# Clearing the sorted-token buffer in two phases: where a transformer block's zeros, constant rows and last bounds are written

## The chip, the cores and the metric

The kernel runs on one core of a Trainium2 chip. TensorE (PE) multiplies matrices, VectorE (DVE), ScalarE (ACT) and GpSimd (POOL) work on tiles, and SyncE (SP) issues most of the DMA transfers. A DMA can be issued from SP's queue or from ACT's; GpSimd issues the indirect ones. The metric is the device time of one execution in microseconds (us); lower is better.

## The reference, cut to what matters

The input is four images of 64 channels and 56 x 56 = 3136 positions. Three stages follow each other:

```python
h = tok(x)                                 # 3x3 unfold, hidden layer, sigmoid gate on the taps, projection
h = layernorm(h + attn(h, edges))          # 8 heads of 8, 3136 x 3136 scores per head, a bias per key from the edge list
h = layernorm(h + ffn(h))                  # 16 experts, top 2 per token, own layernorm inside
```

`attn` adds `col_bias[h, key]` to every score and takes a softmax over the keys. `ffn` sends each token to its two best experts of 16.

## The kernel before, in words

The work is cut into 28 chunks of 448 tokens, seven to an image (`CHUNKS = TOTAL = 28`, `NCH = 7`). Three functions run one after the other, each ended by a barrier of all engines.

`tok_phase` (lines 211 to 892) makes the tokens and what attention reads. One iteration `it` handles one chunk: PE runs five `hidden` products, five `gate` products, five `mix` products and the projection to queries and keys; ACT takes the results and computes the tanh (`gate_tanh`, L687); DVE multiplies the gated taps (`gated`, L834). Queries and keys are split in three bf16 parts: ACT writes the high part (`high_part`, L695) into `part[it % 2]`, DVE the middle part (`middle_part`, L844 to L850), GpSimd the low part (`low_part`, L424, which raises `lo_rdy`). SP's `store(it)` then issues six DMAs (L386) that copy these parts to `q_rows` and `k_rows` in HBM. There are two `part` buffers, so `high_part(it)` waits until the stores of chunk `it - 2` have landed. ACT calls `high_part(it - 1)` in iteration `it`, and behind it, in the same program order, the padding copies of the next image (`pad_pieces`, L666), which wait for that image's load (L327).

SP's queue in this phase is one list in program order. `store(it)` first issues a piece of zeros into `sorted_tokens` (L379: 128 partitions x 1840 floats = 920 KB), in every one of the 28 iterations, and only then waits for `lo_rdy`. Behind the six stores come, in certain iterations, the image loads (after chunks 4, 6, 11 and 13), the expert weights (after chunk 2, four DMAs of 512 KB), the constant rows (after chunk 4: two DMAs, L373, of 3200 KB and 3136 KB, from an input in HBM to `q_rows` and `k_rows`), and the bias rows (after chunk 26: four DMAs of 147 KB, L407). After the last chunk SP waits for the image maxima (`bown`), issues the small copy `kmax` (L411) and waits for everything it issued.

In the middle of the phase the edge list becomes the key bias: one-hots on DVE (L739, L741), their weights on GpSimd (L451), counts on PE, 25 indirect gathers of edge attributes on GpSimd (L492, iterations 16 to 21). At the end DVE forms a bound on the scores: the reduction `amax_b` (L883), `kmax` moved to other partitions by a DMA, their product (L887), a PE product, a reduction, a GpSimd all-reduce and a flag (L891) which every engine reads before it goes on.

`maximum_phase` does nothing unless the flag is set. `fused_phase` (from L1060) runs attention in 28 iterations `n`; between its matrix products it routes finished chunks to the experts. Inside an iteration four head pairs `p` follow each other; SP loads the next queries, then stores the mixed values with `store_mixed(n, p)` (L1298), then goes on to the next pair. From n = 1 on GpSimd scatters the tokens of chunk n - 1 into `sorted_tokens`; regions of that buffer belong to groups of four chunks and are used in turn, three of them (`REGION_ROWS` = 34304 rows of 64 floats each). From n = 5 on expert tiles are loaded from it. At n = 6, 13 and 20 SP also loads the keys of the next image, about 0.9 MB per pair.

Of the kernel before, what the change touches and what calls it, by code (L numbers as in the profile page):

```python
# [55 lines left out]
REGION_ROWS = EXP * REGION + TILES * P  # L56
assert TILES >= GROUP * CH * 2 // P + EXP - 1 and REGION % P == 0 and TILES % 4 == 0
# [23 lines left out]
class Core:  # L81


    def __init__(self, nc, io, out, ctx):
# [41 lines left out]
        self.d_w = scratch("expert_weights", [EXP, P, 2 * C + FF], F32)  # L126

# [6 lines left out]
def tok_phase(k):  # L134

    nc, io = k.nc, k.io
    with ExitStack() as ctx:
# [123 lines left out]
        fill_rows = k.d_x.rearrange("(p r) c -> p (r c)", p=P)  # L261
# [60 lines left out]
        with nc.Block() as block:  # L322
            @block.sync
            def _(sp):
# [10 lines left out]
                load(0, SPLIT_ROWS, HW)  # L335
# [6 lines left out]
                sp.dma_start(k.bo[:], io["L0_attn_bo"].partition_broadcast(TM)).then_inc(tok_in, 16)  # L342
                sp.wait_ge(pad_dve, 6)
# [26 lines left out]
                def constant_rows():  # L370

                    for d_rows, name, width in ((k.d_q, "c_q_rows", NP), (k.d_k, "c_k_rows", N)):
                        sp.dma_start(slots_of(d_rows)[:, :, BIAS_SLOT:SLOTS, :].rearrange("h d s n -> h d (s n)"),  # L373
                                     io[name].unsqueeze(0).to_broadcast([B * H, HD, 2 * width])).then_inc(written, 16)

                def store(it):

                    b, c = divmod(it, NCH)
                    sp.dma_start(fill_rows[:, it * FILL:it * FILL + FILL], k.zero[:].unsqueeze(1).to_broadcast(  # L379
                        [P, FILL_PARTS, FILL // FILL_PARTS])).then_inc(filled, 16)  # L380
                    sp.wait_ge(lo_rdy, it + 1)
                    for i, (d_rows, slots) in enumerate(((k.d_q, Q_SLOTS), (k.d_k, K_SLOTS))):
                        rows = d_rows[b * H:b * H + H].rearrange("h (d s) n -> (h d) s n", s=SLOTS)
                        for a, at in enumerate(slots):
                            copies = len(range(PRODUCTS)[at])
                            sp.dma_start(rows[:, at, c * CH:c * CH + CH],  # L386
                                         part[it % 2][i * C:i * C + C, a, :].unsqueeze(1).to_broadcast(
                                             [C, copies, CH])).then_inc(stored[it % 2], 16)

                for it in range(TOTAL):  # L390
# [10 lines left out]
                    if it == 4:  # L401
                        constant_rows()
                    if it == TOTAL - 2:
                        sp.wait_ge(written, 32)
                        sp.wait_ge(rowed, 4)
                        for i in range(B):
                            sp.dma_start(slots_of(k.d_k)[i * H:i * H + H, 0:3, BIAS_SLOT, :],  # L407
                                         bias_rows[:, 0:N]).then_inc(bias_out, 16)

                sp.wait_ge(bown, 1)  # L410
                sp.dma_start(kmax[:], amax_b[C:P, :]).then_inc(kmv, 16)  # L411
                for i in range(2):
                    sp.wait_ge(stored[i], STORE * (TOTAL // 2))
                sp.wait_ge(filled, 16 * CHUNKS)
# [212 lines left out]
            def _(act):  # L627
# [82 lines left out]
                high_part(TOTAL - 1)  # L710

            @block.vector
            def _(dve):
# [145 lines left out]
                for it in range(TOTAL):  # L859
# [16 lines left out]
                    if it == BIAS_AT + 1:  # L876
                        split_bias()
                middle_part(TOTAL - 1)
                take_tokens(TOTAL - 2)
                take_tokens(TOTAL - 1)  # L880

                dve.wait_ge(am_rdy, TOTAL)
                v.tensor_reduce(amax_b[:], amax[:].rearrange("p (b c) -> p b c", c=NCH), AX.X,  # L883
                                ALU.max).then_inc(bown, 1)
                dve.wait_ge(bown, 1)
# [174 lines left out]
def fused_phase(k):  # L1060
# [15 lines left out]
    with ExitStack() as ctx:  # L1076
# [83 lines left out]
        carrier = sem("wait_carrier_sp")  # L1160
# [51 lines left out]
        with nc.Block() as block:  # L1212
            @block.gpsimd
            def _(pool):
# [46 lines left out]
                for n in range(ITERS):  # L1261
                    turn = n % NCH == NCH - 1 and n // NCH + 1 < B
                    if n and n % NCH == 0:
                        next_values(n - 1, PAIRS - 1)
# [13 lines left out]
            def _(sp):  # L1278
# [70 lines left out]
                for n in range(ITERS):  # L1349
                    new_keys = n and n % NCH == 0  # L1350
                    turn = n + 1 < ITERS and (n + 1) % NCH == 0
                    for p in range(PAIRS):
# [16 lines left out]
                        if p + 1 < PAIRS:  # L1369
                            store_mixed(n, p)  # L1370
                    store_mixed(n, PAIRS - 1)
# [991 lines left out]
```

## Time and profile before

| | |
|---|---|
| median of 3 runs | 2805.29 us (2804.53 to 2807.23) |
| the profiled execution, its own time | 2805.56 us |
| its span, first to last instruction | 2803.7 us |
| busy: ACT, PE, DVE, POOL | 88%, 92%, 39%, 22% |
| `tok_phase` | from 0 to about 321 us |
| first instruction of the fused phase | 325.0 us; first exp of attention at 332.8 us |
| data moved by DMA | 210.27 MB, of which 66.35 MB before 345 us |

The busy shares are means over stages with different limits. The span is cut below into stages, and in each the reader looks for what an engine waited on last. A row of the timeline gives start, duration, engine, line and what was written from what; the bracket at its end is the idle time of the engine just before, and what ended it.

### The profile page before, as it was taken

The page shows a single profiled execution, that of the slowest core. Times are in us where ns is not written, and L with a number is a line of the kernel's source. Part 1 is how long each engine was busy: PE and PEld are TensorE (multiplying, and loading weights), DVE is VectorE, ACT ScalarE, POOL GpSimd, SP SyncE. Part 2 cuts the span into 40 slices and gives each one's busy share as a digit, 9 for nine tenths or more (in the row PEclk, how much of TensorE's full clock was granted, in tenths as well). Part 3 has the DMA queues.
Part 4 walks back from the last instruction along what each step waited for, and adds up shares of the span by engine and source line. Part 5 has one row for each costly group of instructions (what it writes and reads, how often), then busy time and mean ns, then how long its engine had stood idle before and what let it go on. Part 6 is the DMA issues. An engine that isn't in the chain of part 4 may idle for free. (4 is left out here: it accounts for less than half of the span.)

```text
span 2803.7 us, 63612 instructions
## 1 busy us (share of the span) xinstructions
PE 2572.0 (92%) x20845; PEld 808.9 (29%) x20845; DVE 1100.6 (39%) x3686; ACT 2456.7 (88%) x3272; POOL 616.0 (22%) x672
## 2 busy tenths in 40 slices
PE   7799699999999999999999999999999999999773
PEld 3344222222222222222222222222222222222352
DVE  7686302222222333333333333334333334333387
ACT  5566499999999999999999999999989999999521
POOL 5344001001111102222211222221222221122254
PEclk9899799999999999999999999999999999999755
DMA  5977600000123111222132222221232221222253
GB/s 129 266 203 179 170 25 22 27 26 30 42 59 96 52 51 54 65 57 63 52 85 70 55 60 61 56 57 53 75 83 59 60 63 43 61 55 64 73 126 73
DMA packets 263193, 210.27 MB, mean 75 GB/s; under 512 B 136296, under 2 KB 259048, under 8 KB 262344
## 3 DMA queue, kind: packets, MB, share of 16 engines
q1 hardware_dynamic: 237256, 184.16, 23.6%
q0 software_dynamic: 15136, 12.91, 2.5%
q10 hardware_dynamic: 10464, 9.01, 1.2%
q8 instruction: 175, 2.87, 0.4%
q14 instruction: 162, 1.33, 0.2%
HBM read 113.82 MB, written 100.71 MB: 77 GB/s over the span
## 5 line engine op out<-in xcount | busy, mean ns | idle before, releaser
L1543 ACT ACTIVATE probs<-p_scores 128x896 f32<-128x896 f32 x2688 | 2216.5, 1007 | 70.8 <-PE p_scores L1395 62.7
L1413 PE MATMUL p_mixed<-probs,stage_v 128*9 128x448 f32 x10752 | 1272.0, 545 | 13.4 <-DVE mixed L1584 10.9
L1395 PE MATMUL p_scores<-stage_q,stage_k 64*128 64x448 bf16 x5376 | 813.0, 358 | 48.7 <-ACT probs L1543 15.2
L1395 PEld LDWEIGHTS p_scores<-stage_q,stage_k 64*128 64x128 bf16 x5376 | 202.8, 93 | 1071.9 <-ACT probs L1543 970.9
L1255 POOL DMA_INDIRECT sorted_tokens<-x_token_major,sorted_rows x216 | 204.9, 949 | 1019.3 <-DVE sorted_rows L1722 961.8
L1761 DVE COPY tile_turned<-p_side 64x128 f32<-64x128 f32 x253 | 71.5, 283 | 669.7 <-PE p_side L1464 443.9
L1413 PEld LDWEIGHTS p_mixed<-probs,stage_v 128*9 128x9 f32 x10752 | 160.3, 88 | 349.2 <-issue 175.7
L1584 DVE COPY mixed<-p_mixed 128x448 f32<-128x448 f32 x112 | 69.6, 621 | 294.9 <-PE p_mixed L1413 294.3
L1244 POOL TENSOR_TENSOR block_out<-block_out,gamma 112x256 f32<-112x256 f32 x19 | 13.7, 722 | 652.0 <-DVE block_out L1651 652.0
L1236 POOL DMA_INDIRECT expert_rows<-sorted_tokens,sorted_rows x152 | 142.9, 940 | 59.6 <-issue 45.4
L540 PE MATMUL p_h<-gated_taps,tok_w 128*64 128x448 f32 x280 | 118.4, 559 | 7.0 <-DVE gated_taps L834 7.0
L687 ACT ACTIVATE gate_tanh<-p_s,tok_b_half 128x448 f32<-128x448 f32 x140 | 83.8, 633 | 45.9 <-DVE gated_taps L834 33.6
L518 PE MATMUL p_h<-padded_and_a_row_on,tok_w 128*64 128x448 f32 x224 | 103.6, 573 | 17.8 <-DVE padded_and_a_column_on L724 12.9
L2110 ACT ACTIVATE tile_turned<-p_scores 64x128 f32<-64x128 f32 x69 | 18.6, 271 | 108.1 <-PE p_scores L2039 58.9
L532 PE MATMUL p_s<-hidden,tok_w 64*128 64x448 f32 x280 | 83.1, 593 | 21.3 <-ACT hidden L673 19.8
L1460 PE MATMUL p_side<-tile_turned,tile_weights 65*128 65x128 f32 x506 | 100.3, 279 | 0.0
L1456 PE MATMUL p_side<-ident,tile_tokens 128*64 128x128 f32 x253 | 75.2, 297 | 27.0 <-DMA tile_weights<-expert_weights 13.5
L1600 DVE RECIPROCAL recips<-denominator_sums 64x112 f32<-64x112 f32 x108 | 90.7, 840 | 2.1
L1764 DVE TENSOR_SCALAR tile_hidden<-p_side 128x128 f32<-128x128 f32 x253 | 69.3, 274 | 46.7 <-PE p_side L1464 45.5
L1961 POOL DMA_INDIRECT expert_rows<-sorted_tokens,sorted_rows x72 | 69.7, 969 | 77.7 <-DMA sorted_tokens<-tile_outputs 42.7
L1464 PE MATMUL p_side<-tile_weights,tile_hidden 128*128 128x64 f32 x506 | 86.8, 253 | 0.0
L834 DVE SCALAR_TENSOR_TENSOR gated_taps<-gate_tanh,padded_and_a_row_on 128x448 f32<-128x448 f32 x112 | 76.5, 706 | 21.8 <-ACT gate_tanh L687 21.6
(269 smaller groups left out, 2168.2 us busy)
## 6 DMA issues: line engine op xcount, KB each, us to landing
tile_weights<-expert_weights SPq DMA_DIRECT2D x257, 128.0 KB
sorted_tokens<-zeros SPq DMA_DIRECT2D x28, 920.0 KB
mixed_rows<-mixed SPq DMA_DIRECT2D x112, 224.0 KB, 2.3
stage_q<-q_rows SPq DMA_DIRECT2D x112, 112.0 KB, 2.2
tile_tokens<-sorted_tokens SPq DMA_DIRECT2D x322, 32.0 KB
sorted_tokens<-tile_outputs SPq DMA_DIRECT2D x322, 32.0 KB
tile_weights<-expert_weights ACTq DMA_DIRECT2D x65, 128.0 KB
stage_k<-k_rows SPq DMA_DIRECT2D x16, 392.0 KB, 4.7
```

What stands on the lines that cost most here:

```text
L518: m = mm(p_h1[0:C, 0:CH], k.w1[:, s, :], window(slot_buf(b, s), c, TAPS_LO[s]), start=(s == 0), stop=(s == NSLOT - 1))
L532: mm(p_s[(NSLOT * it + s) % BANKS][:, 0:CH], k.w2[half, s, :], h1[half, :], start=True, stop=True).then_inc(s_sum, 1)
L540: m = mm(p_h[C:P, 0:CH], k.w3[:, s, :], ts[:, s, :], start=(s == 0), stop=(s == NSLOT - 1))
L687: a(th[:, i % 2, :], p_s[i % BANKS][:, 0:CH], ACT.Tanh, bias=k.b2[:, s:s + 1], scale=0.5).then_inc(th_rdy, 1)
L1236: nc.gpsimd.indirect_dma_start(yg[m % 2][:, a, t, :], None, k.d_x, bass.IndirectOffsetOnAxis(ap=pos[:, m, a, t:t + 1], axis=0)).then_inc(g ...
L1255: nc.gpsimd.indirect_dma_start(k.d_x, bass.IndirectOffsetOnAxis(ap=pos[:, j, a, t:t + 1], axis=0), k.x_tm[:, j * 4 + t, :], None).then_inc ...
L1395: m = mm(p_sc[u % AHEAD][:, h, 0:CH], kst[p][at, u * P:u * P + P], qst[p][at, :], start=True, stop=True)
L1413: m = mm(p_mx[o32:o32 + HD + 1, 0:CH], vst[p][:, h, t, :], probs[:, t % RING, h, :], start=(r == 0), stop=(r == ROUNDS - 1))
L1460: mm(p_side[:, 0:P], wt[s][0:C + 1, C:C + FF], xT[half_][:], start=True, stop=True).then_inc(side_in, 1)
L1464: mm(p_side[:, 2 * P:2 * P + C], hT[half_][:], wt[s][:, 0:C], start=True, stop=True).then_inc(side_in, 1)
L1543: a(probs[:, u % RING], p_sc[u % AHEAD][:, :, 0:CH], ACT.Exp).then_inc(e_rdy, 1)
L1600: normal(v.reciprocal(rec[:, at], dsum[:, at]))
```

## The change

1. The zeros are written by pieces of whole rows instead of columns of the buffer (`cleared_rows`; 3680 rows, the same 920 KB). Ten of them (`FIRST_FILLS`, the first region) are issued in `tok_phase`, at the odd iterations 1 to 19; the other 18 in the fused phase, behind `store_mixed` of pairs 0 to 2 in n = 0 to 5, with two waits on GpSimd and one on SP that keep scatters behind them.
2. The constant rows are issued in eight parts of one image's heads (800 or 784 KB each), one behind the stores of each even chunk from 6 to 20, instead of two DMAs behind chunk 4.
3. In the first list of SP, the load of the first image's rows 32 to 56 stands behind seven small loads instead of ahead of them.
4. `kmax` and the four bias-row DMAs are issued from ACT's queue after its last `high_part`, instead of SP's; the bias rows no longer stand ahead of the last chunk's stores.
5. DVE's reduction `amax_b` stands ahead of the last two `take_tokens` instead of behind them.

```diff
+PIECE_ROWS = FILL * P // C
+FIRST_FILLS = -(-REGION_ROWS // PIECE_ROWS)
+SECOND_FILLS = -(-2 * REGION_ROWS // PIECE_ROWS)
...
+def cleared_rows(k, piece):
+
+    rows = FILL * P // C
+    return (k.d_x[piece * rows:piece * rows + rows, :].rearrange("r c -> (r c)").rearrange("(p f) -> p f", p=P),
+            k.zero[:].unsqueeze(1).to_broadcast([P, FILL_PARTS, FILL // FILL_PARTS]))
...
-                load(0, SPLIT_ROWS, HW)
                 sp.dma_start(tgt[:], io["L0_attn_edge_index"][1].rearrange("(p c) -> p c", p=P)).then_inc(edges_in, 16)
...
                 sp.dma_start(k.bo[:], io["L0_attn_bo"].partition_broadcast(TM)).then_inc(tok_in, 16)
+                load(0, SPLIT_ROWS, HW)
...
-                def constant_rows():
-
-                    for d_rows, name, width in ((k.d_q, "c_q_rows", NP), (k.d_k, "c_k_rows", N)):
-                        sp.dma_start(slots_of(d_rows)[:, :, BIAS_SLOT:SLOTS, :].rearrange("h d s n -> h d (s n)"),
-                                     io[name].unsqueeze(0).to_broadcast([B * H, HD, 2 * width])).then_inc(written, 16)
+                def constant_rows(i):
+
+                    d_rows, name, width = ((k.d_q, "c_q_rows", NP), (k.d_k, "c_k_rows", N))[i % 2]
+                    at = slice(i // 2 * H, i // 2 * H + H)
+                    sp.dma_start(slots_of(d_rows)[at, :, BIAS_SLOT:SLOTS, :].rearrange("h d s n -> h d (s n)"),
+                                 io[name].unsqueeze(0).to_broadcast([H, HD, 2 * width])).then_inc(written, 16)
...
-                    sp.dma_start(fill_rows[:, it * FILL:it * FILL + FILL], k.zero[:].unsqueeze(1).to_broadcast(
-                        [P, FILL_PARTS, FILL // FILL_PARTS])).then_inc(filled, 16)
+                    if it % 2 == 1 and it // 2 < FIRST_FILLS:
+                        sp.dma_start(*cleared_rows(k, it // 2)).then_inc(filled, 16)
                     sp.wait_ge(lo_rdy, it + 1)
...
-                    if it == 4:
-                        constant_rows()
-                    if it == TOTAL - 2:
-                        sp.wait_ge(written, 32)
-                        sp.wait_ge(rowed, 4)
-                        for i in range(B):
-                            sp.dma_start(slots_of(k.d_k)[i * H:i * H + H, 0:3, BIAS_SLOT, :],
-                                         bias_rows[:, 0:N]).then_inc(bias_out, 16)
-
-                sp.wait_ge(bown, 1)
-                sp.dma_start(kmax[:], amax_b[C:P, :]).then_inc(kmv, 16)
+                    if it % 2 == 0 and 6 <= it < 6 + 4 * B:
+                        constant_rows((it - 6) // 2)
+
...
                 take_h(TOTAL - 1)
                 high_part(TOTAL - 1)
+                act.wait_ge(bown, 1)
+                act.dma_start(kmax[:], amax_b[C:P, :]).then_inc(kmv, 16)
+                act.wait_ge(written, 16 * 2 * B)
+                act.wait_ge(rowed, 4)
+                for i in range(B):
+                    act.dma_start(slots_of(k.d_k)[i * H:i * H + H, 0:3, BIAS_SLOT, :],
+                                  bias_rows[:, 0:N]).then_inc(bias_out, 16)
...
                 middle_part(TOTAL - 1)
-                take_tokens(TOTAL - 2)
-                take_tokens(TOTAL - 1)
-
                 dve.wait_ge(am_rdy, TOTAL)
                 v.tensor_reduce(amax_b[:], amax[:].rearrange("p (b c) -> p b c", c=NCH), AX.X,
                                 ALU.max).then_inc(bown, 1)
+                take_tokens(TOTAL - 2)
+                take_tokens(TOTAL - 1)
...
                 for n in range(ITERS):
+                    if n == GROUP + 1:
+                        pool.wait_ge(more_filled, 16 * (SECOND_FILLS - FIRST_FILLS))
+                    if n == 2 * GROUP + 1:
+                        pool.wait_ge(more_filled, 16 * (CHUNKS - FIRST_FILLS))
...
                             store_mixed(n, p)
+                            fill = FIRST_FILLS + n * 3 + p
+                            if fill == SECOND_FILLS:
+                                sp.wait_ge(more_filled, 16 * (SECOND_FILLS - FIRST_FILLS))
+                            if fill < CHUNKS:
+                                sp.dma_start(*cleared_rows(k, fill)).then_inc(more_filled, 16)
```

## Rows read from the trace of the kernel before

**Rows 1.** Busy time per engine in two stretches of the fused phase.

```profile
core 0: us, PE busy (x) PEld busy (x) DVE busy (x) ACT busy (x) POOL busy (x), PEclk, DMA share, GB/s
824.00:906.00 82.00, 80.87 (x713) 23.19 (x711) 23.93 (x95) 82.00 (x105) 10.13 (x12) 1.00 0.37 91
1000.00:2000.00 1000.00, 965.00 (x8334) 270.56 (x8336) 362.86 (x1362) 973.14 (x1222) 209.44 (x230) 0.99 0.23 61
```

**Rows 2.** Who waited for whom, 0 to 345 us: total, times, longest.

```profile
ACT qk_parts_chunk L695 <- DMA k_rows<-qk_parts_chunk: 25.2, 3, 17.9
```

**Rows 3.** ScalarE in order of time, around its waits for DMA.

```profile
86.16 0.63 ACT L695 ACTIVATE qk_parts_chunk<-p_qk,attn_bqk 128x448 bf16<-128x448 f32 x1 [3.62 <-DMA k_rows<-qk_parts_chunk]
...
97.61 0.57 ACT L666 ACTIVATE padded_and_a_row_on<-image 64x448 f32<-64x448 f32 x1 [3.44 <-DMA image<-in_x]
...
122.82 0.63 ACT L695 ACTIVATE qk_parts_chunk<-p_qk,attn_bqk 128x448 bf16<-128x448 f32 x1 [17.95 <-DMA k_rows<-qk_parts_chunk]
...
255.17 0.64 ACT L695 ACTIVATE qk_parts_chunk<-p_qk,attn_bqk 128x448 bf16<-128x448 f32 x1 [3.60 <-DMA k_rows<-qk_parts_chunk]
```

**Rows 4.** SyncE's issues around the constant rows.

```profile
92.32 0.62 SPq L373 DMA_DIRECT2D q_rows<-in_c_q_rows  x1
...
94.38 10.75 SPq L386 DMA_DIRECT2D q_rows<-qk_parts_chunk  x3
105.17 10.12 SPq L386 DMA_DIRECT2D k_rows<-qk_parts_chunk  x3
```

**Rows 5.** VectorE in order of time, the same iterations.

```profile
101.92 1.28 DVE L834 SCALAR_TENSOR_TENSOR gated_taps<-gate_tanh,padded_and_a_row_on 128x448 f32<-128x448 f32 x2 [2.04 <-ACT gate_tanh L687]
...
123.49 0.68 DVE L844 SCALAR_TENSOR_TENSOR qk_rest<-p_qk,attn_bqk,qk_parts_chunk 128x448 f32<-128x448 f32 x1 [17.96 <-ACT qk_parts_chunk L695]
```

**Rows 6.** Short stretches (columns as rows 1): constant rows moving, then bias rows.

```profile
102.00:106.00 4.00, 4.00 (x13) 1.45 (x12) 3.05 (x5) 2.44 (x4) 0.00 (x0) 0.54 1.03 350
308.00:309.00 1.00, 1.00 (x7) 1.00 (x7) 0.00 (x0) 0.00 (x0) 0.00 (x0) 0.50 0.36 113
310.00:311.00 1.00, 0.96 (x7) 0.65 (x6) 0.00 (x0) 0.00 (x0) 0.00 (x0) 0.50 0.45 151
```

**Rows 7.** DMA queues, 240 to 256 us: packets, MB, share; q0 carries the gathers.

```profile
q0 software_dynamic: 221, 0.01, 47.6%
q1 hardware_dynamic: 1870, 2.36, 41.9%
```

**Rows 8.** SyncE's issues for chunk 19.

```profile
234.29 0.69 SPq L379 DMA_DIRECT2D sorted_tokens<-zeros  x1
...
240.43 2.39 SPq L386 DMA_DIRECT2D k_rows<-qk_parts_chunk  x3
```

**Rows 9.** All engines in order of time, the end of the token phase.

```profile
306.13 0.61 DVE L850 TENSOR_REDUCE qk_abs_max<-qk_parts_chunk 128x1 f32<-128x448 bf16 x1
306.36 1.03 POOL L424 TENSOR_TENSOR qk_parts_chunk<-qk_rest,qk_parts_chunk 128x448 bf16<-128x448 f32 x1 [3.37 <-DVE qk_parts_chunk L849]
...
306.97 3.23 SPq L407 DMA_DIRECT2D k_rows<-padded_and_a_column_on  x4
...
310.86 4.95 SPq L386 DMA_DIRECT2D q_rows<-qk_parts_chunk  x3
...
311.61 0.40 DVE L814 TENSOR_TENSOR values<-p_tokens_values,attn_bv 64x32 f32<-64x32 f32 x2
...
315.85 1.91 SPq L386 DMA_DIRECT2D k_rows<-qk_parts_chunk  x3
317.80 0.60 SPq L411 DMA_DIRECT2D k_abs_max<-qk_abs_max_image  x1
319.65 0.15 DVE L887 TENSOR_TENSOR score_bound<-qk_abs_max_image,k_abs_max 64x4 f32<-64x4 f32 x1 [7.42 <-DMA k_abs_max<-qk_abs_max_image]
...
320.98 0.14 DVE L891 TENSOR_SCALAR need_maximum<-bound_max_all 1x1 int32<-1x1 f32 x1 [0.55 <-POOL bound_max_all L502]
```

**Rows 10.** All engines in order of time, the first chunk's hidden layer.

```profile
17.93 0.91 PE L518 MATMUL p_h<-padded_and_a_row_on,tok_w 128*64 128x448 f32 x2
...
20.36 1.28 ACT L673 ACTIVATE hidden<-p_h,tok_b 64x448 f32<-64x448 f32 x2
```

More of the change, by code:

```diff
@@ L260, in tok_phase @@
         moe_in = sem("expert_inputs_loaded")
-        fill_rows = k.d_x.rearrange("(p r) c -> p (r c)", p=P)
         TOTAL = B * NCH
@@ L400, in _ @@
                         expert_weights()
-                    if it == 4:
-                        constant_rows()
-                    if it == TOTAL - 2:
-                        sp.wait_ge(written, 32)
-                        sp.wait_ge(rowed, 4)
-                        for i in range(B):
-                            sp.dma_start(slots_of(k.d_k)[i * H:i * H + H, 0:3, BIAS_SLOT, :],
-                                         bias_rows[:, 0:N]).then_inc(bias_out, 16)
-                sp.wait_ge(bown, 1)
-                sp.dma_start(kmax[:], amax_b[C:P, :]).then_inc(kmv, 16)
+                    if it % 2 == 0 and 6 <= it < 6 + 4 * B:
+                        constant_rows((it - 6) // 2)
                 for i in range(2):
                     sp.wait_ge(stored[i], STORE * (TOTAL // 2))
-                sp.wait_ge(filled, 16 * CHUNKS)
+                sp.wait_ge(filled, 16 * FIRST_FILLS)
                 sp.wait_ge(moe_in, 16 * 12)
@@ L1159, in fused_phase @@
         constants_set = sem("constants_set")
-        carrier = sem("wait_carrier_sp")
+        more_filled = sem("sorted_tokens_cleared")
         num_in = sem("numerators_in")
```

## The prediction, on record before the change ran

> **What bounds the kernel now.** I read the busy time by stages first. From 333 us on the kernel belongs to ScalarE: 973 of 1000 us busy, and 82.00 of 82.00 even in the iteration that loads new keys [rows 1]. Nothing in the change removes work from ScalarE there, so this stretch can only lose. The gain must come from the first 321 us. There I read who waited for whom: ScalarE waited 25.2 us in three pieces for the landing of query and key stores [rows 2]. The timeline places them: 3.62 us before `high_part(5)`, 17.95 before `high_part(7)`, 3.60 before `high_part(21)`; a fourth wait, 3.44 us, is for an image load [rows 3]. Then SP's own list, to see what stood ahead of the late store: the two constant-row DMAs, and behind them stores whose three issues take 10.75 and 10.12 us instead of the usual 2 [rows 4]. Last the end of the phase, where the flag at 320.98 hangs on `kmax` at 317.80, which stands behind everything else in SP's list [rows 9].
>
> **The change part by part.**
>
> *Constant rows in eight parts, half of the zeros gone.* The two DMAs are 3200 + 3136 KB = 6.49 MB. At the 350 GB/s of the stretch in which they move [rows 6] that is 18.5 us, and the stall is 17.95. VectorE sat idle for the same 17.96 us and has no other reason to be late [rows 5]: all of it comes back if the stores of chunk 5 are in time. With the change only the image load (0.92 MB) and one zero piece (0.94 MB) stand ahead of these stores: 1.86 MB / 350 = 5.3 us from about 90, and the stores, issued at 94.4 for some 4 us, land near 100, against a need at 122.82 - 17.95 = 104.9. Term: -17.95; bound, if a small stall stays: -15.
>
> *The image load behind chunk 4* loses the zero piece of chunk 4 ahead of it: 2.7 us at 350 GB/s. It was late by 3.44 [rows 3], but VectorE was free only 2.04 us before its next gated tap [rows 5], so no more than 2.04 counts at once. Term -2.0, bounds 0 and -3.4.
>
> *The stall before `high_part(5)`* stays: expert weights behind chunk 2, the piece of zeros of chunk 3 (odd, so it is kept) and the stores of chunk 3 follow each other as before. Term 0.
>
> *What the parts cost where they go.* An even chunk from 6 to 18 now has behind its stores one part (0.8 MB) and one piece of zeros (0.94 MB); an odd one has nothing behind. So a pair moves 1.76 MB beside its stores where it moved 1.88. The burst itself is hidden as long as it drains before the odd chunk's stores, some 8.5 us later. How long a part takes is the open price. At the rate of rows 6 it is 2.3 us. But the only rows before that show a DMA over eight heads, the bias rows, show the engines' share at 0.36 to 0.45 and 113 to 151 GB/s [rows 6]: 5.3 to 7.1 us for 0.8 MB. The parts also run over eight heads, where the old DMA ran over 32. I take 4.7 us, half of the full rate; 4.7 + 2.7 = 7.4 us, just under 8.5, so hidden outside the gathers.
>
> The Trainium skill, DMA: Bandwidth & Descriptors (Why a DMA increments its semaphore by 16 and not by 1), says that a DMA is spread over the largest number of engines up to 16 that divides the slowest dimension of both sides, which makes eight of a part and 16 of the old DMA. The share of 0.36 to 0.45 agrees. By full rate the next term would be nearly 0, by half rate it is what follows.
>
> *In the gathers* it is not hidden. From 240 to 256 us q0 holds the engines for 47.6% and SP's queue only 41.9% [rows 7]; the stores of chunk 19, issued by 242.82 [rows 8], landed at 255.1, which is the third stall [rows 3]. With the change one part stands ahead of them in addition: +4.7 us, less about 2 for the slack at 0.8 busy before 240 and the absent piece of chunk 18. Term +2.5; bounds -3.6 (stall gone) and +7.1 (a part at the slowest rate, no slack).
>
> *The end of the phase* has two chains; both must be done. The flag: `qk_abs_max` is done at 306.74, `amax_b` now follows at once (0.2), ACT issues `kmax` by 307.6, and as 317.80 to 319.65 shows [rows 9] it is there 1.85 us after its issue starts. So VectorE's product no longer waits for it but for `take_tokens` of chunk 27, done at 312.0 [rows 9], +0.2 for the reduction put ahead: 312.2 instead of 319.65, -7.4. Stores and bias rows: `lo_rdy` at 307.4, so the last stores are issued from there instead of 310.86 and 315.85, and the bias rows run beside them from ACT instead of ahead of them. 0.69 + 0.60 MB at the 151 GB/s of rows 6 are 8.5 us: 316, against 321.1 where the phase ended. The later chain sets it: -5.2; bounds -7.4 (flag sets it) and -2 (bias rows land at 319). On ACT's queue nothing waits behind these five issues; its next work is 25 us away.
>
> *The start.* Rows 32 to 56 of the first image stand later in SP's list, so the other queue's weights can land sooner. ACT took the first hidden layer at 20.36; PE had it at 18.84 [rows 10]. Term -0.8, bounds 0 and -1.5.
>
> *The fused phase* gets 18 pieces of 2.7 us each, three per iteration, issued behind a `store_mixed` with the next queries already loading, in a queue that moves little there. At n = 6 SP loads about 0.9 MB per pair and ScalarE stays at 82.00 of 82.00 [rows 1]: that is the cover. GpSimd's two waits are on pieces issued three iterations earlier, SP's on pieces of the iteration before; both have long landed. Behind GpSimd's waits stand the scatters, behind SP's the stores of mixed values, and neither is late. Term 0; if the cover is gone, 18 x 2.7 = 48.6.
>
> Sum: -17.95 - 2.0 + 2.5 - 5.2 - 0.8 = -23.5. Against the profiled execution's own time, 2805.56 (span 2803.7 and 1.9 around it): 2782.1. The median of the runs is 0.27 lower, within their spread, so I give 2782.
>
> **The rivals.**
>
> *The parts hold up more stores.* If a part takes 7.1 us, then a part, a piece (2.7) and two chunks' stores (about 3.9 each by their issue) need 17.6 us of the eight engines in a pair of iterations of 17; from chunk 14 on the gathers come on top. Backlog then grows by a microsecond or two per pair and stalls chunks 15, 17, 19. For: the rate of the bias rows. Against: those are short sources limited by their issue, too. Some 10 us lost: 2792. It decides from about 6.5 us per part.
>
> *Everything is better than I take it.* With zeros gone after chunk 19, the third stall vanishes (-3.6 in place of +2.5), the flag's chain sets the end (-7.4), the start gives 1.5: -32.5, 2773. For: the total moved in the gathers falls. Against: what stands ahead of chunk 19's stores does not fall.
>
> *The pieces in attention are not covered* (the other side). Pieces land between the small transfers that attention lives on, and ScalarE waits for them: up to 48.6 us, 2831. It passes no-change plus 0.2% from 1.6 us per piece, (23.5 + 5.6) / 18. Against: rows 1.
>
> *The change does not do what it says:* the stores of chunk 5 are late because of the backlog that expert weights, zeros and image load leave at 90 us, not because of the constant rows, and the big stall only shrinks to 12: 2799. Against: 18.5 us of transfer match 17.95 of stall.
>
> **How the numbers follow.** Forecast (2777 to 2787 by itself) 0.59; parts hold up stores 0.18; everything better 0.15; pieces not covered 0.03; backlog 0.05. For 8 in 10 the range takes the forecast, most of the better case and the beginning of the worse one: 2772 to 2793. A measurement of this kernel can tell about 0.2%, 5.6 us, from no change. Faster by more: the first three and a part of the backlog case, 0.93; within: 0.04; slower: 0.03.
>
> **What would show it.** No wait of ScalarE before `high_part(7)`; three issues of stores near 2 us everywhere; a wait of 2 to 4 us before `high_part(5)` and one of 4 to 8 us before `high_part(21)`; the constant parts at a DMA share near a half when alone; the flag near 313 and the last landings near 316, counted as if nothing had moved before; the first instruction of the fused phase some 23 us earlier; ScalarE without idle time in n = 0 to 5. I am wrong if stalls show before `high_part` of odd chunks from 9 on, if the barrier waits for bias rows past the time before, or if ScalarE idles in the first six iterations of attention.

## The result, and the profile after

| one group of runs each, the two kernels on the same chip | before | with the change | ratio (95% interval) |
|---|---|---|---|
| the comparison of the change itself | 2806.08 us (4 runs) | 2777.18 (4 runs) | 0.9897 (0.9880 to 0.9914) |
| the same kernel once more | 2799.02 (9) | 2772.84 (4) | 0.9908 (0.9893 to 0.9924) |
| and again | 2796.46 (9) | 2774.41 (5) | 0.9918 (0.9904 to 0.9931) |

The change makes the kernel faster by 28.9, 26.2 and 22.1 us, and no interval reaches 1; 23.5 were forecast. The profiled execution, the slowest of its four, took 2779.12 us, its span is 2777.3, 26.4 below that of before.

Who waited for whom, ScalarE, 0 to 345 us, the profile after ([rows 2] before):

```profile
ACT qk_parts_chunk L697 <- DMA k_rows<-qk_parts_chunk: 10.8, 4, 6.2
...
ACT padded_and_a_row_on L668 <- DMA image<-in_x: 1.2, 1, 1.2
```

25.2 us of waits became 10.8, in four pieces instead of three. ScalarE in order of time shows which one went and which one grew ([rows 3] before; `high_part` is now L697):

```profile
83.97 0.63 ACT L697 ACTIVATE qk_parts_chunk<-p_qk,attn_bqk 128x448 bf16<-128x448 f32 x1 [3.20 <-DMA k_rows<-qk_parts_chunk]
...
93.17 0.57 ACT L668 ACTIVATE padded_and_a_row_on<-image 64x448 f32<-64x448 f32 x1 [1.19 <-DMA image<-in_x]
...
100.66 0.63 ACT L697 ACTIVATE qk_parts_chunk<-p_qk,attn_bqk 128x448 bf16<-128x448 f32 x1
...
214.18 0.63 ACT L697 ACTIVATE qk_parts_chunk<-p_qk,attn_bqk 128x448 bf16<-128x448 f32 x1 [0.80 <-DMA k_rows<-qk_parts_chunk]
...
222.01 0.63 ACT L697 ACTIVATE qk_parts_chunk<-p_qk,attn_bqk 128x448 bf16<-128x448 f32 x1 [0.62 <-DMA k_rows<-qk_parts_chunk]
...
236.17 0.63 ACT L697 ACTIVATE qk_parts_chunk<-p_qk,attn_bqk 128x448 bf16<-128x448 f32 x1 [6.23 <-DMA k_rows<-qk_parts_chunk]
```

The row at 100.66 is `high_part(7)`: no bracket, where 17.95 us stood. Ahead of `high_part(21)` 3.60 became 6.23. SyncE's issues say why the first is gone ([rows 4] before): the stores of chunk 5 (92.19 and 94.19) take some 2 us for three issues, those of chunk 6 (97.65) too, and the first constant part comes behind them.

```profile
92.19 1.97 SPq L396 DMA_DIRECT2D q_rows<-qk_parts_chunk  x3
94.19 1.91 SPq L396 DMA_DIRECT2D k_rows<-qk_parts_chunk  x3
97.65 1.91 SPq L396 DMA_DIRECT2D q_rows<-qk_parts_chunk  x3
...
103.27 0.82 SPq L383 DMA_DIRECT2D q_rows<-in_c_q_rows  x1
```

All engines in order of time at the end of the token phase ([rows 9] before), and one row of SyncE's waits there:

```profile
285.65 0.61 DVE L859 TENSOR_REDUCE qk_abs_max<-qk_parts_chunk 128x1 f32<-128x448 bf16 x1
...
286.29 0.18 DVE L889 TENSOR_REDUCE qk_abs_max_image<-qk_abs_max 128x4 f32<-128x28 f32 x1
...
286.51 0.52 ACTq L714 DMA_DIRECT2D k_abs_max<-qk_abs_max_image  x1
...
286.94 2.29 SPq L396 DMA_DIRECT2D q_rows<-qk_parts_chunk  x3
287.12 4.24 ACTq L718 DMA_DIRECT2D k_rows<-padded_and_a_column_on  x4
289.26 3.52 SPq L396 DMA_DIRECT2D k_rows<-qk_parts_chunk  x3
...
293.18 0.14 DVE L899 TENSOR_SCALAR need_maximum<-bound_max_all 1x1 int32<-1x1 f32 x1 [0.64 <-POOL bound_max_all L504]
```

```profile
SPq L418 <- DMA k_rows<-qk_parts_chunk: 2.9, 1, 2.9
```

The flag is set 7.5 us after the last `qk_abs_max` began, where before it was 14.85. Now SyncE is the later one: its wait of 2.9 us, at the line that awaits the bias rows, ends at 295.8, 2.4 us behind the flag; the profile names the last landing in `k_rows`, that of the key stores, which went out beside them. From that reduction to attention's first exp it is 19.92 us, where it was 26.63.

The first iterations of attention after the change, n = 0, 3, 4 and 5, as busy times:

```profile
core 0: us, PE busy (x) PEld busy (x) DVE busy (x) ACT busy (x) POOL busy (x), PEclk, DMA share, GB/s
305.60:387.60 82.00, 77.74 (x625) 16.56 (x625) 2.50 (x4) 82.00 (x105) 0.00 (x0) 0.98 0.27 77
...
551.60:633.60 82.00, 77.90 (x656) 18.53 (x658) 17.75 (x62) 82.00 (x105) 7.53 (x8) 1.00 0.19 64
633.60:715.60 82.00, 76.55 (x650) 18.21 (x643) 21.06 (x80) 81.02 (x103) 7.54 (x8) 1.00 0.18 60
715.60:797.60 82.00, 77.97 (x658) 21.93 (x654) 23.61 (x94) 76.54 (x97) 7.54 (x8) 0.96 0.29 88
```

ScalarE stays full in n = 0 to 3 while the zeros move. In n = 4 and 5 it has idle time, 1.0 and 5.5 us; before it was 1.6 and 1.8 in the same two. The extra 3.7 us in n = 5 lie at 722 to 731, ahead of that iteration's first piece of zeros (735.4). Two later runs show that the zeros do not make them. In e8 below the last zeros are issued at 483, and the same iteration has 5.6 us of idle time; in c2, the changed kernel once more, the zeros move there and it has 2.1. The same iteration as busy times, e8, then c2:

```profile
708.60:790.60 82.00, 78.20 (x656) 22.10 (x652) 23.62 (x94) 76.42 (x97) 7.54 (x8) 0.96 0.19 53
```

```profile
714.60:796.60 82.00, 79.89 (x697) 22.74 (x693) 23.83 (x95) 79.87 (x102) 7.53 (x8) 0.99 0.29 91
```

In the first profile of the change PE sat idle for 3.00 us ahead of an expert product at 723.5, then the granted clock read 0.50 (1.2 GHz) from 723 to 729, and ScalarE waited 4.36 us for PE; in e8 it is 2.77, 0.50 from 717 to 722, and 4.13. Why PE's wait differs between executions stays open.

**Where the 26.4 us are.** How much the start of each of ScalarE's marks moved since the mark above it, after minus before, in the two profiles:

| up to | forecast of the step | measured |
|---|---|---|
| first `hidden` (20.36 to 18.59) | -0.8 | -1.8 |
| `high_part(5)` | 0 | -0.4 |
| `high_part(7)` (image load and big stall) | -20.0 | -20.0 |
| `high_part(18)` | 0 | +0.6 |
| `high_part(21)` (gathers) | +2.5 | +2.6 |
| `high_part(27)` | 0 | -1.5 |
| first exp (end of phase) | -5.2 | -6.7 |
| end of the span | 0 | +0.8 |
| sum | -23.5 | -26.4 |

### The profile page after: what moved, and what is told of

The parts are those of the page before. It is cut to its first block and busy times, and to the rows that moved or that the text cites. A ratio compares the mean times of both kernels' runs of the same rounds, so it can differ in the third digit from the quotient of the medians.

```text
span 2777.3 us, 63620 instructions
## 1 busy us (share of the span) xinstructions
PE 2568.9 (92%) x20845; PEld 808.3 (29%) x20845; DVE 1101.4 (40%) x3686; ACT 2456.6 (88%) x3272; POOL 617.1 (22%) x672
## 5 line engine op out<-in xcount | busy, mean ns | idle before, releaser
L1477 PEld LDWEIGHTS p_side<-tile_turned,tile_weights 65*128 65x128 f32 x506 | 82.4, 203 | 8.5 <-issue 8.5
```

The source lines that it names most:

```text
L1477: mm(p_side[:, 0:P], wt[s][0:C + 1, C:C + FF], xT[half_][:], start=True, stop=True).then_inc(side_in, 1)
```

## The experiments

All are the changed kernel but for the edit shown, in three groups of runs; "the changed kernel" within a group is c1 or c2, the first group (e1 to e4) had none, so these four compare with the 0.9897 to 0.9918 of the table. The intervals are some 4 us to either side: differences of a few us, as in e3 to e8 and e10, are not clear of the noise in the time, and there the profiles carry the argument. "The end" is the time from the start of the last `qk_abs_max` to the first exp; "the gathers" are the waits before `high_part(17)` to `(21)`.

**e1, constant rows whole again.**

```diff
...
-                    if it % 2 == 0 and 6 <= it < 6 + 4 * B:
-                        constant_rows((it - 6) // 2)
+                    if it == 4:
+                        constant_rows()
...
```

> The changed kernel, with the constant rows alone put back: two DMAs over 32 heads behind chunk 4. My account (these 6.5 MB stand ahead of chunk 5's stores): the wait before high_part(7) comes back with 16 to 19 us, the wait before high_part(21) falls from 6.2 us to 2 to 4, and the time is 2790 to 2796 us, about 16 above the changed kernel's 2777. The rival (a backlog of expert weights, zeros and image load made those stores late, and with half of the zeros gone that backlog is gone): the wait before high_part(7) is under 8 us and the time is 2777 to 2784.

2787.36 us, ratio 0.9960 (0.9947 to 0.9972), below my 2790 to 2796 and clear of the changed kernel. ScalarE in order of time:

```profile
85.32 0.63 ACT L696 ACTIVATE qk_parts_chunk<-p_qk,attn_bqk 128x448 bf16<-128x448 f32 x1 [3.90 <-DMA k_rows<-qk_parts_chunk]
...
119.36 0.63 ACT L696 ACTIVATE qk_parts_chunk<-p_qk,attn_bqk 128x448 bf16<-128x448 f32 x1 [17.59 <-DMA k_rows<-qk_parts_chunk]
```

The stall is back, 17.59 us against 17.95, although the zeros are still halved: the constant rows made it, and the rival of the backlog at 90 us falls. There is no wait in the gathers here, where I expected 2 to 4 us.

**e2, all zeros in the token phase.**

```diff
-                    if it % 2 == 1 and it // 2 < FIRST_FILLS:
-                        sp.dma_start(*cleared_rows(k, it // 2)).then_inc(filled, 16)
+                    sp.dma_start(*cleared_rows(k, it)).then_inc(filled, 16)
...
-                            if fill < CHUNKS:
-                                sp.dma_start(*cleared_rows(k, fill)).then_inc(more_filled, 16)
...
```

> The changed kernel, with all 28 pieces of zeros in the token phase again, one ahead of each chunk's stores, and none in attention. My account (a part keeps eight of the sixteen engines for some 8 us, so a pair of chunks with two pieces and a part needs about 21 us of them and has 17): waits before high_part from chunk 9 on, mostly of odd chunks, 8 to 25 us in all, and a time of 2785 to 2802. The rival (splitting the constant rows is the whole gain, zeros are hidden anywhere): no new waits, 2775 to 2781.

2782.14 us, ratio 0.9942 (0.9929 to 0.9955), below my 2785 to 2802: more than half of the gain without moving a piece of zeros to attention. There is no wait before `high_part(7)`, the other side of e1.

ScalarE in order of time:

```profile
97.11 0.58 ACT L667 ACTIVATE padded_and_a_row_on<-image 64x448 f32<-64x448 f32 x1 [3.49 <-DMA image<-in_x]
...
221.04 0.63 ACT L696 ACTIVATE qk_parts_chunk<-p_qk,attn_bqk 128x448 bf16<-128x448 f32 x1 [4.92 <-DMA k_rows<-qk_parts_chunk]
```

The image wait is back at its old size (3.44 before), the waits in the gathers sum to 6.6 us, the end takes 22.25. No backlog shows before the gathers: there my expectation missed.

**e3, items 4 and 5 undone** (bias rows and `kmax` on SyncE, reduction last).

```diff
-                act.wait_ge(bown, 1)
-                act.dma_start(kmax[:], amax_b[C:P, :]).then_inc(kmv, 16)
-                act.wait_ge(written, 16 * 2 * B)
-                ...
+                sp.wait_ge(bown, 1)
+                sp.dma_start(kmax[:], amax_b[C:P, :]).then_inc(kmv, 16)
...
```

> The changed kernel, with the end of the token phase put back: amax_b behind the last take_tokens, bias rows behind chunk 26 and kmax behind everything on SyncE's queue. My account (what the two queues gain at the end): from the last qk_abs_max to the first exp of attention 26.6 us as in the kernel before, against 19.9 in the changed one; time 2782 to 2786. The rival (with the zeros of chunk 27 gone, SyncE's queue alone would have been nearly as early): 21 to 23 us from qk_abs_max to the first exp, time 2778 to 2781.

2777.36 us, ratio 0.9925 (0.9913 to 0.9938). The end takes 23.57 us, by neither account: 3.65 of the 6.7 come back against the profile above, not all. What is left, 3.1 us, comes from what this kernel keeps: no piece of zeros goes ahead of the last chunk's stores, and the three issues of its query stores, 4.95 us in [rows 9], take 2.76 here, behind the same four bias rows. e2 is the other side: it has that piece and keeps items 4 and 5, and its end is 2.3 us longer than the 19.92 above. I had not named that.

**e4, item 3 undone.**

```diff
+                load(0, SPLIT_ROWS, HW)
                 sp.dma_start(tgt[:], io["L0_attn_edge_index"][1].rearrange("(p c) -> p c", p=P)).then_inc(edges_in, 16)
...
-                load(0, SPLIT_ROWS, HW)
```

> The changed kernel, with the load of rows 32 to 56 of the first image ahead of the seven small loads again. My account (the load competes with ScalarE's weights): the first hidden layer on ScalarE at 20.4 us instead of 18.6, and all of it kept to the end: time 2778 to 2780, 1.8 above the changed kernel. The rival (the lead is eaten by a later wait of the same phase): first hidden layer at 20.4, first exp of attention not later than 305.8, time 2776 to 2778.

2773.37 us, ratio 0.9908 (0.9895 to 0.9921), below both accounts: nothing lost that the time can tell. Its first `hidden` is at 20.21. In the twelve profiles of the changed kernel and the other edits, all with the item in place, it lies between 18.59 and 20.21, 19.4 in the mean. The weights had landed by 14.3 in all twelve (15.54 here); what differs is how long PE takes. Two executions of the changed kernel, the first profile and that of c1:

```profile
12.89 3.95 PE L520 MATMUL p_h<-padded_and_a_row_on,tok_w 128*64 128x448 f32 x6 [12.89 <-DVE padded_and_a_column_on L733]
...
18.59 1.28 ACT L675 ACTIVATE hidden<-p_h,tok_b 64x448 f32<-64x448 f32 x2
```

```profile
12.91 4.71 PE L520 MATMUL p_h<-padded_and_a_row_on,tok_w 128*64 128x448 f32 x6 [12.91 <-DVE padded_and_a_column_on L733]
...
19.94 0.63 ACT L675 ACTIVATE hidden<-p_h,tok_b 64x448 f32<-64x448 f32 x1 [1.36 <-PE p_h L520]
```

So item 3 gives 0.2 to 1.8 us against the 20.36 of before, 1.0 in the mean, by PE's pace in that execution. The granted clock reads 1.00 from 14 us on in both; what sets the pace stays open.

**c1 and c2, the changed kernel again** (no edit).

> The changed kernel itself, for comparison with the others of this group on the same chip. Both accounts: the ratio to the kernel before stays near 0.990; wait of ScalarE before high_part(21) about 6 us, before high_part(5) about 3 us, none before high_part(7).

> The changed kernel once more, for comparison within this group, and a third look at its waits in the gathers, which were 7.6 us in the first profile and 0 in the second. My account by now: the wait there is set by how long the gathers' packets hold the DMA engines in that execution (26.8% against 18.8% for the same 544 packets), so it lies anywhere from 0 to 8 us, with q0's share; the wait before high_part(5) is 3 to 4 us again and none stands before high_part(7). Rival: the 6.2 us are a property of the kernel and 0 was the exception: 5 to 8 us again. Ratio near 0.990 by both.

Times in the table above. c1 has no wait in the gathers at all, c2 has 6.95 us (ScalarE in order of time):

```profile
216.81 0.64 ACT L697 ACTIVATE qk_parts_chunk<-p_qk,attn_bqk 128x448 bf16<-128x448 f32 x1 [3.25 <-DMA k_rows<-qk_parts_chunk]
...
235.04 0.64 ACT L697 ACTIVATE qk_parts_chunk<-p_qk,attn_bqk 128x448 bf16<-128x448 f32 x1 [3.70 <-DMA k_rows<-qk_parts_chunk]
```

The DMA queues over some 50 us of the gathers (packets, MB, share of the engines' time), first profile of the change, then c1, then c2; q0 carries the gathers, and 48 of their 800 packets fall behind the stretch in the first:

```profile
q1 hardware_dynamic: 6207, 8.54, 55.1%
q0 software_dynamic: 752, 0.04, 24.7%
```

```profile
q1 hardware_dynamic: 7755, 10.01, 63.6%
q0 software_dynamic: 800, 0.04, 18.0%
```

```profile
q1 hardware_dynamic: 6852, 9.30, 58.3%
q0 software_dynamic: 800, 0.04, 23.0%
```

The same 25 gathers hold the engines for 24.7, 18.0 and 23.0% of the stretch, and the waits are 7.65, 0 and 6.95 us. A packet lasts longer in the profile where other work moves beside it (those of the part behind chunk 10 0.48 us in the median alone, in e7, and 0.68 beside zeros, in the first profile), so the share may be as much the wait's companion as its cause.

**e5, parts of 16 heads**, behind chunks 6, 10, 14 and 18.

```diff
-                    at = slice(i // 2 * H, i // 2 * H + H)
+                    at = slice(i // 2 * 2 * H, i // 2 * 2 * H + 2 * H)
...
-                    if it % 2 == 0 and 6 <= it < 6 + 4 * B:
-                        constant_rows((it - 6) // 2)
+                    if it in (6, 10, 14, 18):
+                        constant_rows((it - 6) // 4)
```

> Four parts of 16 heads (1600 or 1568 KB) behind chunks 6, 10, 14 and 18 in place of eight parts of 8 heads. If a part of eight heads was slow because only eight engines carry it, a part of 16 heads takes about as long as one of 8 heads did (4.7 to 5.5 us for twice the bytes, DMA share near 1 and at least 300 GB/s when it is alone), the longest wait in chunks 19 to 21 is 4 to 7 us, and the time is 0 to 3 us below the changed kernel. Rival: the rate belongs to the rows (DRAM to DRAM, short pieces) and not to the count of heads: a part of 16 heads takes 9 us or more at a share near a half, the wait before high_part(21) grows to 9 us or more, waits show before high_part(9), (13) or (17), and the time is 3 to 10 us above.

2773.97 us, ratio 0.9914 (0.9901 to 0.9928), 1.1 us above c1: the same. The longest wait in chunks 19 to 21 is 1.25 us, not 4 to 7. The disputed price can be seen at chunk 10, where a part and a piece of zeros move. In both kernels the part is issued near 138 (137.84 and 138.41). By its packets in the trace, the part of 8 heads moves from 139.4 to 145.5 and the part of 16 heads, with twice the bytes, from 139.8 to 146.1; part and zeros together end near 148 in both.

The rate of a part is clean only where no zeros move beside it, as in e7 (parts of 8 heads) and e8 (parts of 16) below. Behind the same chunk, busy times with the columns of [rows 1], e7, then e8:

```profile
140.00:141.00 1.00, 1.00 (x9) 0.73 (x10) 0.90 (x3) 0.97 (x3) 0.00 (x0) 1.00 0.48 205
141.00:142.00 1.00, 1.00 (x5) 0.19 (x1) 1.00 (x3) 0.97 (x3) 0.00 (x0) 1.00 0.48 205
```

```profile
140.00:141.00 1.00, 1.00 (x8) 0.56 (x6) 1.00 (x4) 1.00 (x3) 0.00 (x0) 1.00 1.01 410
141.00:142.00 1.00, 0.65 (x3) 0.00 (x0) 1.00 (x2) 0.97 (x3) 0.00 (x0) 1.00 1.08 410
```

All packets of these four rows are the part's: none is under 8 KB, where those of the zeros are under 2 KB. The part of 8 heads moves at a share of 0.48 and 205 GB/s and takes 4.5 us from its first packet to its last; the part of 16 heads at a full share and 410 GB/s, 5.3 us for twice the bytes. So the eight heads halved the rate, and neither the rows nor the way from HBM to HBM did. The Trainium skill, DMA: Bandwidth & Descriptors (Why a DMA increments its semaphore by 16 and not by 1), has a DMA run on the largest number of engines up to 16 that divides the slowest dimension of both sides; the shares of 0.48 and 1.01 to 1.08 agree.

**e6, the same four parts behind chunks 6, 8, 10 and 12**, so that none moves in the gathers.

```diff
-                    if it % 2 == 0 and 6 <= it < 6 + 4 * B:
-                        constant_rows((it - 6) // 2)
+                    if it in (6, 8, 10, 12):
+                        constant_rows((it - 6) // 2)
```

> The same four parts of 16 heads, behind chunks 6, 8, 10 and 12, so that no part moves in the gathers. If the part ahead of chunk 19's stores is what made the wait before high_part(21) longer than before (6.2 instead of 3.6 us), the waits before high_part(19) to (21) fall together below 2 us, the fused phase begins 5 to 7 us earlier than in the changed kernel, and the time is about 6 us below it. Rival: the gathers and the remaining pieces of zeros alone make this wait: 3 to 6 us remain before high_part(21), and the time moves by less than 3 us.

2770.90 us, ratio 0.9904 (0.9888 to 0.9919), 1.9 below c1. No wait in the gathers; but c1 had none either, so the first exp came only 0.7 us earlier, not 5 to 7. Whether the part ahead of chunk 19's stores makes the wait could not show in this group.

**e7, all zeros in attention**, four pieces in a row behind each pair of n = 0 and 1.

```diff
-                    if it % 2 == 1 and it // 2 < FIRST_FILLS:
-                        sp.dma_start(*cleared_rows(k, it // 2)).then_inc(filled, 16)
...
+                            for fill in range(12 * n + 4 * p, min(12 * n + 4 * p + 4, CHUNKS)):
+                                if fill in (12, 24):
+                                    sp.wait_ge(more_filled, 16 * fill)
+                                sp.dma_start(*cleared_rows(k, fill)).then_inc(more_filled, 16)
```

> No zeros in the token phase; all 28 pieces in attention, four in a row behind each pair of n = 0 and 1 and the rest of n = 2. My account (zeros in attention cost nothing, the piece behind chunk 2's weights makes the wait before high_part(5), and the pieces at odd chunks add to the gathers' wait): wait before high_part(5) 0 to 1 us instead of 3, image wait 0 instead of 1.2, waits in the gathers 3 to 5 us, token phase 5 to 8 us shorter, ScalarE without idle time in n = 0 to 2, and the time 5 to 8 us below the changed kernel. Rival: four pieces in a row (3.7 MB, about 11 us at 350 GB/s) hold up the next pair's queries, or GpSimd's longer waits its scatters: ScalarE idles for 5 us or more in n = 0 to 2, and the time is the same as that of the changed kernel or above.

2768.97 us, ratio 0.9902 (0.9887 to 0.9917), 3.9 below c1. Busy times with the same columns, two stretches of an iteration's length from 2.8 us behind its first exp:

```profile
301.60:383.60 82.00, 77.23 (x634) 16.60 (x626) 2.50 (x4) 82.00 (x105) 0.00 (x0) 1.00 0.53 175
383.60:465.60 82.00, 77.81 (x654) 18.50 (x656) 17.63 (x62) 82.00 (x106) 7.76 (x8) 1.00 0.48 167
```

At 175 GB/s, over twice the 77 of the change, ScalarE is full, and the rival falls. In the token phase the wait before `high_part(5)` is 2.31 us and the image wait 0.91; I had expected at most 1 and 0. The first exp comes 2.6 us earlier than in c1, not 5 to 8: again c1 had no gathers' wait to give back. This kernel has all eight parts and no zeros in the gathers, and waits for nothing there.

**e8, e6 and e7 together; e9, the expert weights in attention's n = 3 as well.** e8 is the two edits above; e9 adds:

```diff
-                    if it == 2:
-                        expert_weights()
...
+                            if n == 3 and p == 0:
+                                expert_weights()
...
+                        if n == GROUP:
+                            sp.wait_ge(more_filled, 16 * (CHUNKS + 4))
```

> Four parts of 16 heads behind chunks 6, 8, 10 and 12, and all 28 zeros in attention. My account: nothing is left in the gathers but stores, so no wait there in any execution; the wait before high_part(5), 2 to 2.5 us, stays, since it is the expert weights behind chunk 2 that make it; 3 to 5 us below the changed kernel. Rival: the moved zeros and the parts were not what made the waits, and the time is within 1.5 us of the changed kernel.

> As the kernel with both, and the four loads of the expert weights (2 MB) moved from behind chunk 2 to attention's n = 3, awaited ahead of the first expert tile at n = 4. My account: the wait before high_part(5) goes as well (2.3 us) and the image wait (0.9 us), ScalarE stays without idle time in n = 0 to 3, so 2.5 to 3.5 us below the kernel with both, 6 to 8 below the changed kernel. Rival: the wait before high_part(5) comes from the two stores of chunks 3 and 4 and the zero set-up alone and stays at 2 us or more: same time as with both.

e8: 2770.49 us, ratio 0.9904 (0.9888 to 0.9919), 3.9 below c2. e9: 2768.81 us, 0.9898 (0.9883 to 0.9913), 5.6 below c2 and the fastest of its group; but 5.6 us are about what a measurement can tell, and the intervals overlap. e9 is 1.7 below e8, not 2.5 to 3.5. ScalarE around `high_part(5)`, e8, then e9:

```profile
83.53 0.63 ACT L694 ACTIVATE qk_parts_chunk<-p_qk,attn_bqk 128x448 bf16<-128x448 f32 x1 [2.54 <-DMA k_rows<-qk_parts_chunk]
84.06 1.27 ACT L672 ACTIVATE hidden<-p_h,tok_b 64x448 f32<-64x448 f32 x2
```

```profile
81.60 0.63 ACT L683 ACTIVATE qk_parts_chunk<-p_qk,attn_bqk 128x448 bf16<-128x448 f32 x1
...
84.60 1.28 ACT L661 ACTIVATE hidden<-p_h,tok_b 64x448 f32<-64x448 f32 x2 [2.38 <-PE p_h L506]
```

The wait for DMA is gone, and 2.38 us of waiting for PE's next product stand in its place: counted from the first `hidden` of each (18.84 and 19.52), this `hidden` begins only 0.1 us earlier. A wait of 2.5 us before `high_part(5)` costs next to nothing, because PE is not ready anyway. e9 has no DMA wait at all in the token phase behind its start, and its first exp, 300.36, is still no earlier than e8's 298.62.

**e10, only item 5 undone** (the reduction behind `take_tokens`).

```diff
+                take_tokens(TOTAL - 2)
+                take_tokens(TOTAL - 1)
                 dve.wait_ge(am_rdy, TOTAL)
                 v.tensor_reduce(amax_b[:], amax[:].rearrange("p (b c) -> p b c", c=NCH), AX.X,
                                 ALU.max).then_inc(bown, 1)
-                take_tokens(TOTAL - 2)
-                take_tokens(TOTAL - 1)
```

> Only item 5 undone: the reduction stands behind the last two take_tokens again; the small copy and the bias rows stay on ScalarE's queue. My account of the end: the reduction then comes about 5.4 us later, the copy and the four bias rows queue behind it, and their landing sets the end of the phase: last maximum to first exp 24 to 26 us instead of 20, and 3 to 5 us above the changed kernel. Rival: the landing of the last key stores sets the end in either case (the flag was done 2.9 us before the last landing), and last maximum to first exp stays within 1.5 us of 20.

2778.43 us, ratio 0.9927 (0.9912 to 0.9941), 4.0 above c2, with intervals that overlap.

All engines in order of time at the end of e10's token phase:

```profile
292.09 0.18 DVE L891 TENSOR_REDUCE qk_abs_max_image<-qk_abs_max 128x4 f32<-128x28 f32 x1
292.31 0.52 ACTq L714 DMA_DIRECT2D k_abs_max<-qk_abs_max_image  x1
292.92 3.41 ACTq L718 DMA_DIRECT2D k_rows<-padded_and_a_column_on  x4
...
295.40 0.14 DVE L899 TENSOR_SCALAR need_maximum<-bound_max_all 1x1 int32<-1x1 f32 x1 [0.55 <-POOL bound_max_all L504]
```

The end takes 23.01 us, against 20.11 in c2: 2.9 more, less than the 4 to 6 I expected and beyond the rival's 1.5. The flag is not the last here: the bias rows go out behind the late reduction, and SyncE's wait for them ends at 299.4, 4 us behind it. So an early reduction gains by the landing of the bias rows. With the reduction late, moving the DMAs to ScalarE's queue is worth only 23.57 - 23.01 = 0.6 us (e3 and e10, of different groups); what it is worth with the reduction early was not run.

## Why the forecast came out as it did

**The big stall and the image load** carry the forecast, and they measured -20.0 against -20.0. e1 shows the cause, since the whole constant rows alone bring 17.59 us back, and e2 the other side, with every piece of zeros and no such stall. The rival of the backlog falls; its 2799 was summed wrongly, too: a stall that shrinks to 12 is 12 us above the forecast, 2794, with the other terms kept.

**The part's price** (4.7 us, half of the full rate) is borne out by e7, where the part behind chunk 10 takes 4.5 us alone. The sum with a piece of zeros, 7.4 us, was short. In the first profile part and zeros behind chunk 10 move from 139.4 to 147.8, 8.4 us, and run past the next stores' issue at 146.98: at 144 all packets are the part's, at 146 all are zeros at a share of 0.52 and 202 GB/s, as if the engines that carried the part had their zeros still to do. It was hidden even so, as the missing waits from chunk 8 to 18 show, so not because the burst had drained, as I argued, but because the stores behind it had time to spare. The rival of parts that hold up more stores falls outside the gathers.

**The gathers** were +2.6 in the profile, +2.5 in the sum, but that agreement is partly luck. I priced the wait before `high_part(21)` as a property of the kernel; it belongs to the execution. Six profiles have the same load there (the first, c1, c2, e3, e4, e10): the waits sum to 7.65, 0, 6.95, 3.3, 4.75 and 7.2 us, and that before `high_part(21)` alone lies in my 4 to 8 in three. What the kernel seems to decide is whether a wait can occur: with the odd pieces of zeros only (e1, e6), parts only (e7) or neither (e8, e9) none did, in one profile each. With every zero piece and every part (e2) it was 6.6, with every zero piece and no part (before) 3.6, with a part of 16 heads at chunk 18 and the odd pieces (e5) 1.25. I had argued that what stands ahead of chunk 19's stores decides; the runs point to the sum of what moves in the gathers: the nine profiles in which SyncE's queue moves 8.5 to 12.5 MB there wait 0 to 7.65 us, the five with 4.7 to 7.6 MB not at all. That is no proof, as c1 waits for nothing at 10.01 MB, and why the waits differ between executions is not settled. Two of my own signs failed here as well: three store issues take up to 5.30 us (at 220.4) and not 2, and a stall shows before `high_part(19)`, 0.80 us in the first profile and 3.25 in c2.

**The end** was mis-sized and partly mis-explained: -5.2 forecast, -6.7 in the profile. The bounds (-7.4, -2) held it, and the later chain is the last landing, as I wrote: shifted back by the 20.5 us gained earlier, the flag is at 313.7 (I said 313) and SyncE's wait ends at 316.3 (316), so that step alone is -4.9. Most of the rest, 1.7 us, lies behind it. From the end of the flag to SyncE's first issue of attention it takes 4.06 us where the flag is last (before and e3), but from the end of SyncE's wait 2.3 where the wait is last (the first profile, c1, c2, e2, e10); I compared the two ends as if the same way lay behind both. And I put the gain down to the moved reduction and queues; they make 3.65 (e3), of which the reduction is nearly all (e10). The other 3.1 come with the piece of zeros that no longer goes ahead of chunk 27's stores (e3, and 2.3 by e2); my sum counts no bytes for it, but my account does not name it.

**The start** was -0.8 with a bound of -1.5, and -1.8 in the profile; over the twelve profiles with the item it is -0.2 to -1.8, -1.0 in the mean, so the first was a fast one and the size not far off. The weights landed earlier as I said; that PE's pace then decides I did not see, and e4's time shows no loss without the item.

**The fused phase at 0**: ScalarE full in n = 0 to 3 with the zeros moving, even at four pieces in a row (e7). My test "no idle time in n = 0 to 5" failed in n = 4 and 5. It was badly drawn, since before, too, ScalarE idled there, and e8 idles as long in n = 5 without zeros. From first exp to the end of the span took 2470.9 us before, 2471.7 after, and 2463.9 to 2470.9 in the other runs, with zeros there and without (e2: 2465.5): a spread of several us that the zeros do not explain, so that a few us of the agreement in the total are luck. The rival of uncovered pieces falls.

So the 2.9 us between -23.5 and -26.4 are the end (-1.5), the start (-1.0), the gathers (+0.1), small shifts in chunks 5, 8 to 18 and 22 to 27 (-1.3), and the fused phase (+0.8), to within rounding.

## What to carry to other kernels

A large transfer put into a queue at once costs what its bytes cost to whoever stands behind it; cut into parts and spread behind stores that have slack, it cost nothing here, even at half the rate, as long as the stores behind each part still landed before their buffer was wanted. In the gathers, with other traffic beside them, waits came in most profiles. Before counting a small wait as gain, look at what the engine would wait for next: here 2.5 us of DMA wait turned into 2.4 us of waiting for PE. When two chains end a phase, count for each what follows it, too. And a wait that depends on contention should be read from several profiles of one kernel before it is priced.

## What the runs showed of the hardware

A DMA over eight heads ran at a share of 0.48 and 205 GB/s (e7), one over 16 heads at the full share and 410 (e8), so that twice the bytes took little longer, 5.3 us after 4.5. Twenty-five gathers that move 0.04 MB held 18.0 to 24.7% of the engines' time over 50 us in three executions of one kernel, and only 9.6% in e6 (DMA queues of e6 over its gathers):

```profile
q1 hardware_dynamic: 7605, 7.62, 51.1%
q0 software_dynamic: 800, 0.04, 9.6%
```

What moved beside them does not settle it: it was 15.3% in e1 with 7.53 MB on SyncE's queue, and 13.3% in e2 with 12.54 MB.

Early matmuls of one and the same kernel took 3.95 or 4.71 us for six, at a granted clock of 1.00 in both.
